# Ternary feed-forward layer of a twelve-layer decoder: taps folded into the up-projection weights, batches interleaved, weights prepared in the scan stage

## What was changed

- Each tap's weight is multiplied into a copy of the quantised up-projection weights (WK, made by GpSimd), so that three accumulating matmuls over shifted columns give the convolved hidden layer, and SiLU reads it from PSUM with the bias.
- Weight sums, quantisation and WK are done in the scan stage, from weights loaded there into space that the first layers have left. The last layers' weights are loaded after the ternary stage.
- The second quantisation leaves whole numbers in bf16; they are transposed by bf16 matmuls and multiplied by ternary bf16 weights, and one scale per token is applied at the end. The clipping of activations is gone.
- The loop over batches is unrolled: the up-projection of a batch stands ahead of the turn and down-projection of the batch before it.
- The layer's normalisation is done in two groups: the first six tiles, whose statistics, tiles and transposes stand ahead of the last batch's turn, then the last two.

```diff
-        if self.reload:
+        if self.reload and g == 0:
...
-        keep_warm(c, pe, 3, 24)
-        pe.wait_ge(self.w_ready.sem, self.w_ready.at(0, 1))
...
-            pe.matmul(PS[:, f % 2, 0:256], self.W1[:, f * P:(f + 1) * P], self.xqt[:, bass.ds(it * S + d * S, S)],
...
-            keep_warm(c, pe, 6, 4)
...
+    def weights_scalar(self, a, junk):
+        self.c.act.link(a, a.activation(junk, self.w1, ACT.Abs, accum_out=self.ab[:, 0:1]))
+        a.activation(junk, self.w2.rearrange("p a b -> p (a b)"), ACT.Abs, accum_out=self.ab[:, 1:2])\
+            .then_inc(self.abs_ready.sem, 1)
+    def weights_tensor(self, pe, bank):
+        pe.wait_ge(self.abs_ready.sem, self.abs_ready.at(0, 1))
+        pe.matmul(self.c.PS[:, bank, 0:2], self.c.one.to_broadcast([P, P]), self.ab, start=True, stop=True)\
+            .then_inc(self.tot_done.sem, 1)
+    def weights_vector(self, v, bank):
+        c = self.c
+        def link(ins):
+            c.dve.link(v, ins)
+        v.wait_ge(self.tot_done.sem, self.tot_done.at(0, 1))
+        v.tensor_scalar(self.isc, c.PS[:, bank, 0:2], 1.0 / 65536.0, 1e-5, ALU.mult, ALU.max).then_inc(self.tot_read.sem, 1)
+        v.wait_ge(self.tot_read.sem, self.tot_read.at(0, 1))
+        link(v.reciprocal(self.sc, self.isc))
+        w2 = self.w2.rearrange("p a b -> p (a b)")
+        link(v.tensor_scalar(self.w1, self.w1, self.sc[:, 0:1], MAGIC, ALU.mult, ALU.add))
+        link(v.tensor_scalar(self.w1, self.w1, MAGIC, 1.0, ALU.subtract, ALU.min))
+        v.tensor_scalar(self.w1, self.w1, -1.0, self.isc[:, 0:1], ALU.max, ALU.mult).then_inc(self.q1_ready.sem, 1)
+        link(v.tensor_scalar(w2, w2, self.sc[:, 1:2], MAGIC, ALU.mult, ALU.add))
+        link(v.tensor_scalar(w2, w2, MAGIC, 1.0, ALU.subtract, ALU.min))
+        v.tensor_scalar(self.W2B, w2, -1.0, None, ALU.max).then_inc(self.q2_ready.sem, 1)
+    def weights_gpsimd(self, g):
+        g.wait_ge(self.q1_ready.sem, self.q1_ready.at(0, 1))
+        g.tensor_tensor(self.WK, self.WK, self.w1.unsqueeze(1).to_broadcast([P, 3, 512]), ALU.mult)\
+            .then_inc(self.wk_ready.sem, 1)
 
...
+        if not self.early:
+            self.weights_tensor(pe, 7)
+        def transposes(b):
+            pe.wait_ge(self.xq_ready.sem, self.xq_ready.at(0, b + 1))
+            for t in range(2):
+                ins = pe.transpose(PS[:, 4 + b, t * P:(t + 1) * P], self.xq[:, 2 * b + t, :], c.ident)
+            ins.then_inc(self.xt_done.sem, 1)
+        def up(b, f):
+            if f == 0:
+                pe.wait_ge(self.xt_ev.sem, self.xt_ev.at(0, b + 1))
+            if b:
+                pe.wait_ge(self.sl_ready.sem, self.sl_ready.at(0, 4 * (b - 1) + f + 1))
+            for k in range(3):
+                ins = pe.matmul(PS[:, f, 0:256], self.WK[:, k, f * P:(f + 1) * P], self.xqt[:, b, k:k + 256],
+                                start=(k == 0), stop=(k == 2))
+            ins.then_inc(self.h_done.sem, 1)
+        def tokens(b, t):
+            if b == 0:
+                pe.wait_ge(self.xt_ev.sem, self.xt_ev.at(0, t + 1))
+            else:
+                pe.wait_ge(self.hq_ready.sem, self.hq_ready.at(0, 2 * (b - 1) + t + 1))
+            for f in range(4):
+                pe.wait_ge(self.sl_ready.sem, self.sl_ready.at(0, 4 * b + f + 1))
+                ins = pe.transpose(PS[:, 4 + t, f * P:(f + 1) * P], self.sl[:, b % 2, f, t * P:(t + 1) * P], c.ident)
+            ins.then_inc(self.ht_done.sem, 1)
+        def turn(b, t):
+            if b == 0:
+                pe.wait_ge(self.xt_ev.sem, self.xt_ev.at(0, 3 + t))
+            elif t == 0:
+                pe.wait_ge(self.z_ready.sem, self.z_ready.at(b - 1, 1))
+            pe.wait_ge(self.hq_ready.sem, self.hq_ready.at(0, 2 * b + t + 1))
+            for f in range(4):
+                ins = pe.matmul(PS[:, 6 + t, f * P:(f + 1) * P], self.hq[:, t, f * P:(f + 1) * P], c.IDB[:, :],
+                                start=True, stop=True, skip_group_check=True)
+            ins.then_inc(self.hqt_done.sem, 1)
+        def down(b):
+            pe.wait_ge(self.hqt_ev.sem, self.hqt_ev.at(0, 2 * b + 2))
             for t in range(2):
                 for f in range(4):
+                    ins = pe.matmul(PS[:, 6, t * P:(t + 1) * P], self.hqt[:, t, f * P:(f + 1) * P],
+                                    self.W2B[:, f * P:(f + 1) * P], start=(f == 0), stop=(f == 3), skip_group_check=True)
+            ins.then_inc(self.y_done.sem, 1)
+        transposes(0)
+        pe.wait_ge(self.wk_ready.sem, self.wk_ready.at(0, 1))
+        pe.wait_ge(self.q2_ready.sem, self.q2_ready.at(0, 1))
+        pe.wait_ge(self.pad_ready.sem, self.pad_ready.at(0, 1))
+        pe.wait_ge(self.x_ready.sem, self.x_ready.at(0, 2))
+        for f in range(4):
+            up(0, f)
+        for b in range(1, B):
+            transposes(b)
+        tokens(0, 0)
+        tokens(0, 1)
+        for b in range(B):
+            if b + 1 < B:
                 for f in range(4):
+                    up(b + 1, f)
+            else:
+                self.end.transposes(pe, 0)
+                keep_warm(c, pe, 2, 8)
+            turn(b, 0)
+            turn(b, 1)
+            if b + 1 < B:
+                tokens(b + 1, 0)
+                tokens(b + 1, 1)
+            else:
+                keep_warm(c, pe, 2, 3)
+            down(b)
...
+        def silus(b):
             for f in range(4):
+                a.wait_ge(self.h_done.sem, self.h_done.at(0, 4 * b + f + 1))
+                if b >= 2 and f == 0:
+                    a.wait_ge(self.ht_done.sem, self.ht_done.at(0, 2 * b - 2))
+                a.activation(self.sl[:, b % 2, f, :], PS[:, f, 0:256], ACT.Silu, bias=self.cb[:, f:f + 1], scale=1.0)\
+                    .then_inc(self.sl_ready.sem, 1)
+        def turned(b):
             for t in range(2):
+                a.wait_ge(self.hqt_done.sem, self.hqt_done.at(0, 2 * b + t + 1))
+                a.activation(self.hqt[:, t, :], PS[:, 6 + t, :], ACT.Copy).then_inc(self.hqt_ev.sem, 1)
+        tokens(0)
+        silus(0)
+        for b in range(1, B):
+            tokens(b)
+        for b in range(B):
+            if b + 1 < B:
+                silus(b + 1)
+            else:
+                self.end.root(a, 0)
+            turned(b)
...
+        if self.x_tile is not None:
+            v.wait_ge(self.x_tile.sem, self.x_tile.at(0, T))
+        for first, n in ((0, 2), (2, 6)):
+            m = slice(first, first + n)
+            link(v.tensor_reduce(self.am[:, m], c.X[:, m, :], AX.X, ALU.max, apply_absolute_value=True))
+            scales(self.am[:, m], self.s1[:, m], self.i1[:, m])
+            for b in range(first // 2, (first + n) // 2):
+                for j in (2 * b, 2 * b + 1):
+                    ins = v.tensor_scalar(self.xq[:, j, :], c.X[:, j, :], self.s1[:, j:j + 1], MAGIC, ALU.mult, ALU.add)
+                link(ins)
+                for j in (2 * b, 2 * b + 1):
+                    ins = v.tensor_scalar(self.xq[:, j, :], self.xq[:, j, :], MAGIC, self.i1[:, j:j + 1], ALU.subtract, ALU.mult)
+                ins.then_inc(self.xq_ready.sem, 1)
+            if first == 0:
+                v.memset(self.xqt[:, :, 0:1], 0.0)
+                v.memset(self.xqt[:, :, 257:258], 0.0).then_inc(self.pad_ready.sem, 1)
+        def quantise(b):
             for t in range(2):
+                v.wait_ge(self.ht_done.sem, self.ht_done.at(0, 2 * b + t + 1))
+                ins = v.tensor_reduce(self.am2[:, t:t + 1], PS[:, 4 + t, :], AX.X, ALU.max, apply_absolute_value=True)
+            link(ins)
+            scales(self.am2, self.s2, self.i2)
+            for t in range(2):
+                ins = v.tensor_scalar(self.tmp[:, t, :], PS[:, 4 + t, :], self.s2[:, t:t + 1], MAGIC, ALU.mult, ALU.add)
+            link(ins)
+            if b:
+                v.wait_ge(self.hqt_done.sem, self.hqt_done.at(0, 2 * b))
+            for t in range(2):
+                v.tensor_scalar(self.hq[:, t, :], self.tmp[:, t, :], MAGIC, None, ALU.subtract).then_inc(self.hq_ready.sem, 1)
+            k2 = self.k2[:, b % 2 * 2:b % 2 * 2 + 2]
+            link(v.tensor_scalar(k2, self.i2, self.isc[:, 1:2], None, ALU.mult))
+        def finish(b):
+            v.wait_ge(self.y_done.sem, self.y_done.at(0, b + 1))
+            for t in range(2):
+                n = 2 * b + t
+                ins = v.scalar_tensor_tensor(c.Z[:, n, :], PS[:, 6, t * P:(t + 1) * P],
+                                             self.k2[:, b % 2 * 2 + t:b % 2 * 2 + t + 1], c.X[:, n, :], ALU.mult, ALU.add)
+            ins.then_inc(self.z_ready.sem, 1)
+        quantise(0)
+        for b in range(B):
+            if b + 1 < B:
+                quantise(b + 1)
+            else:
+                self.end.early_stats(v)
+                self.end.tiles(v, 0)
+            finish(b)
...
+        if self.beside:
+            self.beside.weights_tensor(pe, 1)
         transposes(0, 2, 4)
             inputs(0, part, (0, 1, 2, 3))
+        if self.beside:
```

(121 more changed lines are left out.)

23 lines of the change are left out of this document (4 added, 19 removed).

## What the kernel has to compute

```python
def _layernorm(x, axis=-1, eps=1e-05):
    m = jnp.mean(x, axis=axis, keepdims=True)
    v = jnp.var(x, axis=axis, keepdims=True)
    return (x - m) / jnp.sqrt(v + eps)

def _L1_ffn_ref(x, w1, conv_w, conv_b, w2):       # x (4, 256, 128), w1 (512, 128), w2 (128, 512)
    def act_quant(x):
        scale = 127.0 / jnp.clip(jnp.max(jnp.abs(x), axis=-1, keepdims=True), 1e-05)
        return jnp.clip(jnp.round(x * scale), -128, 127) / scale
    def weight_quant(w):
        scale = 1.0 / jnp.clip(jnp.mean(jnp.abs(w)), 1e-05)
        return jnp.clip(jnp.round(w * scale), -1, 1) / scale
    def bit_linear(x, w):
        return jnp.einsum('bsd,hd->bsh', act_quant(x), weight_quant(w))
    h = bit_linear(x, w1)
    h = depthwise_conv1d(h.transpose(0, 2, 1), conv_w, conv_b)   # 3 taps along s, padding 1, one filter per channel
    h = jax.nn.silu(h.transpose(0, 2, 1))
    return bit_linear(h, w2)
...
```

## The kernel as it stood

| | |
|---|---|
| median of three runs | 1565.79 us (1561.41 to 1566.23) |
| profiled execution, own time / span | 1562.67 us / 1560.9 us |
| mean granted TensorE clock | 0.946 |
| PE busy | 1325.6 us (85%) |
| DVE busy | 960.4 us (62%) |
| ACT busy | 680.7 us (44%) |
| POOL busy | 394.7 us (25%) |
| load of X, 512 KB | 4.4 us from issue to landing |
| load of the first weights, 2176 KB | 10.2 us from issue to landing |

### One profiled run, no edit

How to read it: one execution, slowest core, us unless ns; L and a number is a source line. 1 busy time by engine, 2 the same in 40 slices (tenths; PEclk the granted TensorE clock), 3 DMA queues, 4 the chain that set the end, 5 groups by cost and what they waited for, 6 DMA issues and landing times.

```text
span 1560.9 us, 24327 instructions
## 1 busy us (share of the span) xinstructions
PE 1325.6 (85%) x9021; PEld 835.5 (54%) x9021; DVE 960.4 (62%) x2238; ACT 680.7 (44%) x1924; POOL 394.7 (25%) x325
## 2 busy tenths in 40 slices
PE   7999776888887877868976388899898999999997
PEld 4666553555555533325534255555565666556664
DVE  2556557766674489977677867555674555643334
ACT  4555423456554476624644026422244555422222
POOL 1333102544342077735000243000100433400000
PEclk9999978999998989879989699999999999999998
DMA  9000000000000054460000000000000000000000
GB/s 389 1 1 2 1 1 1 1 1 1 1 1 1 8 142 124 127 251 1 2 1 0 1 1 2 1 1 0 1 2 1 1 1 1 1 1 1 0 0 14
DMA packets 13115, 42.49 MB, mean 27 GB/s; under 512 B 1744, under 2 KB 3920, under 8 KB 12368
## 3 DMA queue, kind: packets, MB, share of 16 engines
q1 hardware_dynamic: 13008, 41.06, 7.6%
HBM read 40.41 MB, written 0.66 MB: 26 GB/s over the span
## 4 chain that ended last, share of the span: by engine, by line
PE 67%; DVE 19%; ACT 6%; issue 4%; POOL 3%; DMA 1%; DVEq 0%; SPq 0%; POOLq 0%; ACTq 0%
PE PS L1071 6%; PE PS L641 6%; PE PS L1056 4%; PE PS L1057 4%; PE PS L325 4%; PE PS L357 3%; PE PS L337 3%; PE PS L707 3%; DVE PS L2069 3%; PE PS L298 2%; PE PS L306 2%; PE PS L366 2%; PE PS L319 2%; PE PS L300 2%; PE PS L2269 1%
## 5 line engine op out<-in xcount | busy, mean ns | idle before, releaser
L549 POOL TENSOR_TENSOR arena<-arena,small 128x768 f32<-128x768 f32 (+1 forms) x64 | 107.7, 1683 | 226.1 <-DVE small L492 117.2
L877 DVE TENSOR_REDUCE arena<-PS 128x2 f32<-128x512 f32 (+1 forms) x192 | 108.9, 610 | 53.4 <-PE PS L635 52.3
L804 ACT ACTIVATE arena<-PS 128x512 f32<-128x512 f32 (+1 forms) x192 | 92.2, 532 | 107.4 <-PE PS L641 107.4
L1160 DVE TENSOR_TENSOR arena<-arena,PS 128x512 f32<-128x512 f32 x82 | 56.4, 688 | 117.1 <-ACT arena L1093 117.0
L1093 ACT ACTIVATE arena<-PS 128x512 f32<-128x512 f32 x82 | 49.0, 597 | 168.0 <-PE PS L1057 167.9
L1884 PE MATMUL PS<-arena,w_consts 128*128 128x512 f32 x128 | 83.3, 742 | 33.1 <-DVE arena L2076 30.0
L429 ACT ACTIVATE arena<-PS,small 128x256 f32<-128x256 f32 (+1 forms) x256 | 110.6, 452 | 0.0
L641 PE MATMUL PS<-arena 32*128 32x256 f32 (+1 forms) x768 | 97.7, 371 | 14.0 <-DVE arena L877 8.9
L635 PE MATMUL PS<-arena 32*128 32x256 f32 (+1 forms) x768 | 94.7, 372 | 2.4 <-DVE arena L877 1.6
L2118 POOL TENSOR_TENSOR arena<-arena 128x512 f32<-128x512 f32 x64 | 80.2, 1267 | 64.6 <-DVE arena L2031 35.9
L500 DVE COPY arena<-PS 128x768 f32<-128x768 f32 (+1 forms) x64 | 69.6, 1087 | 34.6 <-PE PS L337 34.5
(11 more groups left out here) (397 smaller groups left out, 3076.1 us busy)
## 6 DMA issues: line engine op xcount, KB each, us to landing
arena<-rows SPq DMA_DIRECT2D x32, 512.0 KB, 4.8
w_last<-in_last SPq DMA_DIRECT2D x1, 8260.0 KB, 25.5
w_rest<-in_rest SPq DMA_DIRECT2D x1, 6469.5 KB, 37.2
w_last<-in_first SPq DMA_DIRECT2D x1, 4532.5 KB, 21.2
w_last<-in_first SPq DMA_DIRECT2D x1, 2176.0 KB, 10.2
X<-in_x SPq DMA_DIRECT2D x1, 512.0 KB, 4.4
CT<-in_ctxT SPq DMA_DIRECT2D x1, 512.0 KB, 10.8
out<-X SPq DMA_DIRECT2D x1, 512.0 KB, 3.2
```

The source lines that it names most:

```text
L549: g.tensor_tensor(p, p, ri, ALU.mult).then_inc(self.pn_done.sem, 1)
L804: a.activation(self.PT[:, q % 8, :], PS[:, 3 + q % 3, 0:2 * n], ACT.Exp).then_inc(self.e_done.sem, 1)
L877: v.tensor_reduce(dst, src, AX.X, ALU.max, negate=True).then_inc(self.mx_done.sem, 1)
```

## Forecast, written ahead of the run

TensorE was to bound the ternary stage: 4 us to the first taps, 5.5 of taps, 4 of transposes, three 8.7 us periods, then the tail, about 58 us for 75.0; less 17, plus 1 in the scan: 1550 us, 1543 to 1558.

## On the chip

Faster: a run takes 1.3% less time than it did.

The changed kernel took 1545.95 us (median of four runs, 1543.77 to 1547.71), the kernel before 1566.01 us beside it: a ratio of 0.9874, 95% interval 0.9852 to 0.9896. That is 20.1 us less; 1550 was forecast, with a range of 1543 to 1558. The profiled execution took 1544.58 us, with a span of 1542.8 us and a mean granted clock of 0.947.

A forecast was written before the change was run, and what follows sets the result against it.

The forecast's parts named there:

- the engine to reckon by: Ternary stage: VectorE set the pace before; with the outer taps moved, TensorE is busiest, 8.7 us a batch against VectorE's 5.
- A period of 8.7 us: Ternary stage, TensorE per batch: taps 5.5 us, eight transposes 2.2 us and about 1 us of bf16 products.
- Taps were put at 5.5 us: Up-projection on TensorE: twelve taps per batch, each a 128x256 f32 matmul of 0.46 us, cost 5.5 us.
- eight transposes at 0.28 us: Ternary stage on TensorE: eight transposes per batch at 0.28 us each cost 2.2 us of the period.
- Transposes behind the first taps: Ternary stage: 4 us of transposes for all batches, after the first taps and before the three periods.
- The first taps were to start 4 us in: Start of the ternary stage: 4 us pass until the first taps start on TensorE.
- the tail, put at 19 us: Stage's end: last quantisation 4 us, first six tiles' normalisation 5.5, warm-up to store 5.5, second normalisation and transposes 4.
- The stage's sum: Whole ternary stage: 35 to 40 us to the last hidden transposes, with the tail about 58 us, 17 us less.
- The overlap: Loop over batches: TensorE's 8.7 us a batch was taken as the period, VectorE's about 5 us not added.
- The cost in the scan stage: Scan stage: GpSimd's product waits for a 786 KB load and ends near 536, where taps began at 535.53; 1 us lost.
- The slower way: TensorE at 0.50 clock through the ternary stage: periods about 17 us, time about 1575 us; chance of slower 0.03.
- Priced at 5.5 us and a warm-up: Tail: statistics and tiles of the first six tiles, ahead of the last batch's turn on TensorE, cost 5.5 us.

## Afterwards

### Why the prediction was right

**The main cause.** The ternary stage shortened from 75.0 to 54.5 us, from the end of the sixth normalised tile (of eight) to the next layer's first matmul. Two changes make up the 20.5 us, and a third takes some of them back:

- the start, from that tile to the first up-projection: 17.7 us before (787.46 to 805.20) and 6.3 after (787.77 to 794.09), 11.4 less;
- the loop, three periods from the first batch's second quantisation to the last's: 31.9 before (812.45 to 844.36) and 21.3 after (800.64 to 821.94), 10.6 less;
- the tail, from there to the next layer: 18.1 before and 20.3 after, 2.2 more. The 0.7 us that is left lies between start and loop.

The scan stage, on the other hand, grew by 1.5 us.

The start has two causes. In the kernel before, all eight tiles of x were quantised (to about 799.7 us) and then the weights (800.04 to 803.03) before one transpose ran. In the change the first batch goes ahead alone and the weights are ready. With the whole of x put ahead of the first taps again, the time was 1551.3 us, about 5 longer, of which 1.5 is a lower clock in the first taps that may not come from this; with the weights put at the start of the stage 1558.4, 12 longer. The second figure is more than the kernel before paid for its weights (3 us on VectorE), since the folded tap products come with them, VectorE stood still beside GpSimd for 3.5 us, and x had to wait behind them.

The loop was VectorE's before: it was busy 8.94 of 10 us in 815 to 825, and a period of 10.6 us held 6.1 of second quantisation (823.09 to 829.19) and 3.7 of outer taps. In the change the taps are TensorE's and the quantisation takes 4.3 (800.64 to 804.98), as clipping is gone and both tiles of a batch share their small steps. By the rows the taps' move is the larger part of this; the shorter quantisation was not run by itself.

**Was TensorE the engine to reckon by?** The forecast held that the outer taps' move makes TensorE the busiest engine. It is: busy 9.74 of 10 us in 805 to 815, with VectorE at 5.23. But VectorE's loop stands close behind it. With only one tap left the time fell by 5.3 us and not by the 14 us that four times 3.5 us of taps would give, and the periods were 5.6 us but for one at a lower clock.

**A period of 8.7 us was forecast; it was 7.4.** Taps were put at 5.5 us and took 5.2; eight transposes at 0.28 us, that is 2.2, took 0.87 of TensorE's time. The 0.28 was a quarter of a row of four transposes that took 1.11 us, and that row ran at half clock (0.50 in 850.0 to 851.6); four at full clock took 0.60 to 0.66 in the same profile, their start and end included, and back to back eight took 0.87. They also run while ScalarE evicts the turned batch (the turn is the bf16 matmuls that transpose the requantised hidden layer), so the chain has the eviction in their place. What holds the next taps is that eviction and the down-projection behind it. The bf16 form matters here: with turn and down-projection in f32 the period was 9.7 us and the time 9.8 longer.

**Transposes behind the first taps were put at 4 us and took 1.5** (799.51 to 801.04), for the same reason. **The first taps were to start 4 us in; they started 6.3 in**: the forecast counted from 787.46 as the end of the last normalised tile, but that is the sixth, and x's quantisation follows the last two (to 790.69 after the change). From there it took 3.4. The misses partly cancel: -5.2 us for the three periods (26.1 forecast, 20.9 from 801.04 to 821.94), -2.5 and +2.3, and +1.3 for the tail, put at 19 us, which took 20.3 (821.94 to 842.26). The stage's sum was thus 4 us too long, 58 against 54.5. That the time came out as near as it did is in part luck; the path and the engines were right.

**The overlap was taken for granted, and it was there before.** The forecast took the longer of two engines' shares as the period, as if batches overlapped freely. In the kernel before, the next batch's up-projection already ran on TensorE beside the second quantisation (823.32 to 826.28 beside 823.09 to 829.19); the change keeps this, and puts the taps into it. Without it, the folded taps, prepared weights and bf16 left, the kernel took 1570.4 us, 0.4% slower than the kernel before: a period of 14 us, a granted clock of 0.66 in a stretch where TensorE waited for the quantisation, and taps of over 6 us. So here folding taps into TensorE paid only because something else ran beside them; what the unrolled order adds to the overlap of before was not run by itself.

**The cost in the scan stage was put at 1 us and was about 1.5, for another reason.** From the tiles ahead of the scan to those behind it took 153.8 us before and 155.4 after. The forecast had the scan's taps wait for GpSimd's product, which now waits for a load. In the trace the product itself ended in time, at 533.84, but VectorE's step of 2 columns beside it took 2.01 us; with the product out of the way it took 0.13 and the scan stage 154.3 us. The remaining 0.5 us is not assigned. That the other added weight work hides there, as forecast, is borne out: with it taken out of the scan stage and the wait left in, the stage took 155.4 us too. The Trainium skill, "SBUF — State Buffer", section "Who interferes with whom", says that a VectorE instruction with two SBUF inputs contends with a GpSimd instruction that reads SBUF, and calls the port pair that the two share an exclusive lock. The trace agrees: that step reads two tensors from SBUF, and ended within 0.01 us of the product (533.85 and 533.84).

**The slower way did not come.** It was that TensorE runs the whole stage at half clock, for 25 us more. In the changed kernel's profile the granted clock was 1.00 (2.4 GHz) from 786 to 825 us, where taps followed one another. In the tail, where TensorE waited for statistics, it was 0.55 in 825 to 835. In a repetition of the same kernel it was 0.65 in 794 to 798, and the first taps took 7.11 us in place of 5.42; with the last batch's end alone altered, 0.61 and 7.87. So the danger was real, and its price in the first taps about 2 us and not 25.

**Seen in the sum, not named as a loss:** the first six tiles' normalisation was put ahead of the last batch's turn. Priced at 5.5 us and a warm-up, it was in the forecast, but that it need not be there was not said. The last batch was requantised at 826.15 us and its turn came at 835.34; with that normalisation behind the last product the turn followed within 1 us, and the tail took 15.2 and 15.5 us in two profiles, against 20.3 and 19.8. The time fell to 1536.9 and 1537.9 us in two series, 8 to 9 us, of which the tail shows 4 to 5. Normalising all eight tiles at once, as before the change, gave a tail of 15.5 us too, and 1542.0 us.

### What to carry to other kernels

Moving work from VectorE to TensorE paid here because the two work on different batches at once: reckon the period of a loop as the longer of two engines' loops, and then find the step that joins them, here the eviction ahead of the down-projection. Read a unit price from a row at the clock that the new code will have. Normalising a part early cost 4 to 5 us where it stood ahead of the last batch's own products; behind them it was no shorter in the profiles than normalising everything at once. And weights prepared early belong where no small step of VectorE on the path meets GpSimd's large product.

### What the runs showed of the hardware

Beside a GpSimd product some steps of VectorE stood still until it ended: a step of 128x2 with two inputs in SBUF, 0.13 us elsewhere, took 2.01 beside a product of 2.35, and a scaling of 128x512 in SBUF, 0.43 us elsewhere, took 3.52 beside one of 3.49. The same section of the Trainium skill's page counts tensor_scalar among the operations that may contend. The second pair agrees. Not every step is stopped: in the kernel before, a step of 128x256 with one of its two tensors in PSUM took 0.48 us within such a product (511.11 to 513.46), and 0.47 just ahead of it.

```profile
511.30 0.48 DVE L2674 SCALAR_TENSOR_TENSOR arena<-PS,w_last,arena 128x256 f32<-128x256 f32 x1 [0.56 <-ACT arena L2514]
```

TensorE's clock at the same place in the same code was not the same in each execution. In 794 to 798 us, in the first taps of the stage, with TensorE in part waiting ahead of them, the granted clock was 1.00 (2.4 GHz throughout) in the changed kernel's profile and 0.65 (mostly 1.2 GHz) in that of its repetition, the next line; the taps took 5.42 and 7.11 us.

```profile
794.00:798.00 4.00, 4.00 (x14) 3.27 (x13) 1.75 (x9) 0.95 (x2) 0.00 (x0) 0.65 0.00 0
```

Some of the spread of runs, 2 to 9 us within one version, may come from such places; that was not separated.
